# The stencil of the second pass, taken by halves of the planes instead of by direction

## The chip, the cores and the metric

The kernel runs on one core of one Trainium2 chip. The time is device time in microseconds (us) of one execution; the time before is the median of three executions, 2226.83 us (2225.8 to 2227.39).

## What is computed

The input x is 32 images of 64 channels of 128x128 pixels in float32, 2048 planes in all. Two layers are applied, and each adds its result to its input:

```
x = x + hartley_conv(_gn(x), weights1)     # layer 0
x = x + sobel(_gn(x))                      # layer 1
sobel: gx = conv(x, kx), gy = conv(x, ky)  # 3x3, depthwise, zero padding
       sqrt(gx*gx + gy*gy + 1e-8)
_gn:   mean and variance over pairs of channels
```

The first layer is a two-dimensional Hartley transform of each plane, cut to 20x20 modes, mixed over the channels by weights1, and transformed back. The change is in the second layer's Sobel stencil.

## The kernel before

Image rows lie on the 128 partitions, planes and columns on the free axis. Pass 1 reads x and computes the modes; a mixing stage combines them over the channels; pass 2 (function `pass2`) reads x again, adds the inverse transform, takes the Sobel magnitude and writes the output. Only pass 2 is touched.

Pass 2 runs 256 steps of 8 planes, written out in the program one after the other (`over_steps`). A step is numbered r here; the steps come in 8 pairs of tiles of 32 steps each. The 8 planes of a step are two halves, h = 0 and h = 1, of 4 planes (512 elements of the free axis). Each engine has its own list of instructions in program order, and they meet only at semaphores. In step r they do this:

- TensorE: the inverse transform for later steps (`second_axis`, line 1134, for r + 4, and `first_axis`, line 1146, for r + 3); then it waits for `lo_ready`, that is for GpSimd's p_lo of step r, and does the stencil (line 1154): 16 matmuls of 512 columns, in four groups of four. `across(h)` makes the horizontal gradient of half h in PSUM bank 0 of `g_ps[h]`, `down(h)` the vertical one in bank 1 of `g_ps[h]`. In 11 of 32 steps, except in the last pair, `transposes` (line 1120, up to four matmuls) for the next pair of tiles stand between the second and the third group. `second_axis` of the step after waits for their copy by VectorE (line 1301).
- ScalarE: `copy_v` for r + 4 (line 1216), `high` for r + 1 (line 1210, the high part of the stencil's input), four squares (`square_across`, line 1223, from PSUM to the SBUF tile gx2, and `square_down`, line 1229, in place), in the first 8 steps of a pair one copy of coefficients for the next pair (lines 1246 to 1252, in the second of these steps also `corners`, line 1257), and then four square roots (`roots`, line 1235, two for each half), which write their result over bank 1 of `g_ps[h]`.
- VectorE: `finish` of step r - 1 (line 1336, four instructions, two for each half, which read the roots in bank 1 and add them to x), `centre` for r + 3 (line 1308), a copy of transposed coefficients where there is one, and `add` of both halves (line 1314, the sum of the squares, written to bank 1).
- GpSimd: `low` for r + 1 (line 1088) and `neighbours` for r + 3 (line 1083).
- SyncE: stores each half when it is finished, and loads the step 8 later into the slot.

What orders the work around the change are the waits that free the PSUM banks:

```
def across(i, r, h):  pe.wait_ge(squared_across, at(i, r) * 2 + h - 1)
def down(i, r, h):    pe.wait_ge(finished[h], at(i, r))
```

So `across(h)` of step r needs the square of `across(h)` of step r - 1 (the bank has been read), and `down(h)` of step r needs `finish(h)` of step r - 1 (the roots in the bank have been used). `roots(h)` waits for `add(h)`, and stands in ScalarE's list behind all four squares and the coefficients' copy of its step.

Of the kernel before, what the change touches and what calls it, by code (L numbers as in the profile page):

```python
# [967 lines left out]
def pass2(nc, sb, ps, sem, mat, x_p, out_p, mats, xpad, modes, groups, corner, mscale, x_in):  # L968

    ctx = ExitStack()  # L970
    with ctx:  # L971
# [53 lines left out]
        def over_steps(step):  # L1025

            for n in range(ALL):
                step(n // PERIOD, n % PERIOD)

        def at(i, r):  # L1030

            return i * PERIOD + r

        def before(i, r, n):

            return at(i, r) < n

        def beyond(i, r):

            return at(i, r) >= ALL  # L1040

        def pair_of(i, r):
            return i * (PERIOD // PSTEPS) + r // PSTEPS

        def group(i, r):

            g = r % PSTEPS - T_STEP
            return g if 0 <= g < TGRP and not beyond(i, r - r % PSTEPS + PSTEPS) else None
# [5 lines left out]
        @block.sync  # L1054
        def _(sp):
            def store(t, r):

                for q in range(2):
                    sp.wait_ge(finished[q], t * PSTEPS + r + 1)
                    sp.dma_start(out_p[:, planes_of(t, r, q), :], x_of(xpad, r % XSTEPS)[:, 4 * q:4 * q + 4, :])\  # L1060
                        .then_inc(stored[r % XSTEPS], 16)

            def load_next(t, r):
                sp.wait_ge(stored[r % XSTEPS], (t * (PSTEPS // XSTEPS) + r // XSTEPS + 1) * 32)
                u = r + XSTEPS
                load_step(sp, xpad, x_p, t + u // PSTEPS, u % PSTEPS, x_in[r % XSTEPS])

            for n in range(ALL):
                store(n // PSTEPS, n % PSTEPS)
                if n + XSTEPS < ALL:  # L1070
                    load_next(n // PSTEPS, n % PSTEPS)
            for slot in range(XSTEPS):
                sp.wait_ge(stored[slot], ALL // XSTEPS * 32)
# [37 lines left out]
        @block.tensor  # L1111
        def _(pe):
            def transposes(i, r, g):

                t = pair_of(i, r) + 1
                if g == 0:
                    pe.wait_ge(coef_ready, 2 * t + 2)
                pe.wait_ge(v_out, at(i, r) + 5)
                for j in range(4 * g, min(4 * g + 4, NB)):
                    mm = nc.tensor.transpose(t_ps[:, j - 4 * g, :], coef[:, j].rearrange("p q k -> p (q k)"), mat("ident"))  # L1120
                mm.then_inc(pe_t, 1)

            def second_axis(i, r, after_group=None):
                if after_group is not None:
                    pe.wait_ge(coef_out, (pair_of(i, r) + 1) * TGRP + after_group + 1)
                if not before(i, r, 1):
                    pe.wait_ge(v_out, at(i, r))
                if at(i, r) == PSTEPS:
                    pe.wait_ge(cleared, 5)
                for m in range(2):  # L1130
                    p0 = r % PSTEPS * 4 + 2 * m
                    for q in range(2):
                        k = slice(64 * q, 64 * q + NB)
                        mm = nc.tensor.matmul(  # L1134
                            v_ps[:, q, m, :],
                            coef_t[k, r // PSTEPS % 2, p0:p0 + 2, :].rearrange("k p j -> k (p j)"),
                            mat("basis")[k, :], start=True, stop=True)
                mm.then_inc(pe_v, 1)

            def first_axis(i, r):  # L1140
                pe.wait_ge(v_out, at(i, r) + 1)
                if not before(i, r, 1):
                    pe.wait_ge(centred, at(i, r))
                for e in range(2):
                    k = slice(64 * e, 64 * e + NB)
                    mm = nc.tensor.matmul(y_ps[:, e], mat("basis")[k, :], v_sb[k, r % 2], start=True, stop=True)  # L1146
                mm.then_inc(pe_y, 1)

            SMOOTH, SMOOTH_NEG, DIFF = range(3)

            def direction(i, r, h, axis, taps):
                todo = [(p, m, o) for m, o in taps for p in (p_hi, p_lo)]
                for n, (p, m, o) in enumerate(todo):
                    mm = nc.tensor.matmul(g_ps[h][:, axis], stencil[:, m, :],  # L1154
                                          p[:, r % 2, 4 * h:4 * h + 4, o:o + W],
                                          start=n == 0, stop=n == len(todo) - 1)
                return mm

            def across(i, r, h):
                if not before(i, r, 1):  # L1160
                    pe.wait_ge(squared_across, at(i, r) * 2 + h - 1)
                direction(i, r, h, 0, [(SMOOTH_NEG, 0), (SMOOTH, 1)]).then_inc(pe_across, 1)

            def down(i, r, h):
                if not before(i, r, 1):
                    pe.wait_ge(finished[h], at(i, r))
                direction(i, r, h, 1, [(DIFF, 0), (DIFF, 1)]).then_inc(pe_down, 1)

            pe.wait_ge(coef_ready, 2)
            for g in range(TGRP):  # L1170
                if g >= len(tile0_ps):
                    pe.wait_ge((tile0_out, tile0_act)[g % 2], (g - len(tile0_ps)) // 2 + 1)
                for j in range(4 * g, min(4 * g + 4, NB)):
                    mm = nc.tensor.transpose(tile0_ps[g % len(tile0_ps)][:, j - 4 * g, :],  # L1174
                                             coef[:, j].rearrange("p q k -> p (q k)"), mat("ident"))
                mm.then_inc(pe_t, 1)
            pe.wait_ge(coef_out, TGRP)
            second_axis(0, 0)
            second_axis(0, 1)
            pe.wait_ge(setup, 1)  # L1180
            first_axis(0, 0)
            second_axis(0, 2)
            first_axis(0, 1)
            second_axis(0, 3)
            first_axis(0, 2)

            def step(i, r):
                if not beyond(i, r + 4):
                    second_axis(i, r + 4, group(i, r - 1) if r else None)
                if not beyond(i, r + 3) and not before(i, r, 1):  # L1190
                    first_axis(i, r + 3)
                pe.wait_ge(lo_ready, at(i, r) + 1)
                across(i, r, 0)
                across(i, r, 1)
                if group(i, r) is not None:
                    transposes(i, r, group(i, r))
                down(i, r, 0)
                down(i, r, 1)
                if before(i, r, 1):
                    first_axis(i, r + 3)  # L1200

            over_steps(step)

        @block.scalar
        def _(act):
# [13 lines left out]
            def square_across(i, r, h):  # L1219
                act.wait_ge(pe_across, at(i, r) * 2 + h + 1)  # L1220
                if not before(i, r, 1):
                    act.wait_ge(added, at(i, r) * 2 + h - 1)
                nc.scalar.activation(gx2[:, h], g_ps[h][:, 0].rearrange("p n w -> p (n w)"), ACT.Square)\  # L1223
                    .then_inc(squared_across, 1)

            def square_down(i, r, h):
                act.wait_ge(pe_down, at(i, r) * 2 + h + 1)
                f = g_ps[h][:, 1].rearrange("p n w -> p (n w)")
                nc.scalar.activation(f, f, ACT.Square).then_inc(squared_down, 1)  # L1229
# [24 lines left out]
            def corners(t):  # L1254

                act.wait_ge(coef_main, t * 2 + 2)
                nc.scalar.activation(coef[:, 0, :, 0], corner[:, bass.ds(2 * t, 2)], ACT.Copy).then_inc(coef_ready, 1)
# [14 lines left out]
            def step(i, r):  # L1272
                if not beyond(i, r + 4):
                    copy_v(i, r + 4)
                if not beyond(i, r + 1):
                    high(i, r + 1)
                square_across(i, r, 0)
                square_across(i, r, 1)
                square_down(i, r, 0)
                square_down(i, r, 1)  # L1280
                n = r % PSTEPS - COEF_STEP
                if 0 <= n < 8 and not beyond(i, r - r % PSTEPS + PSTEPS):
                    if n == 0:
                        act.wait_ge(pe_t, (pair_of(i, r) + 1) * TGRP)
                    coefficients(pair_of(i, r) + 1, n // 2, n % 2)
                    if n == 1:
                        corners(pair_of(i, r) + 1)
                roots(i, r, 0)
                roots(i, r, 1)
# [101 lines left out]
```

## Time and profile before

| | |
|---|---|
| median of 3 executions | 2226.83 us |
| profiled execution, its own time | 2226.79 us |
| its span, first to last instruction | 2225.0 us |
| granted TensorE clock, mean | 0.988 of full speed |
| TensorE matmuls busy | 2155.2 us (97%) |
| ScalarE busy | 1959.5 us (88%) |
| VectorE busy | 1775.3 us (80%) |
| GpSimd busy | 1601.1 us (72%) |

The span is that of one profiled execution; some 1.8 us of the device time lie outside it. Pass 2 takes its last two thirds. A busy share says how much of the span an engine's records cover, and not that the engine could do no more: the ends of matmuls are modelled, and their records overlap. In the tables of the trace PE is TensorE's matmuls and PEld its weight loads, DVE is VectorE, ACT ScalarE, POOL GpSimd and SP SyncE.

### The profile page before, as it was taken

To read this page: it belongs to the slowest core of one execution; us is meant where nothing else is said; L and a number is where in the kernel's file an instruction comes from. 1 tells how busy PE (TensorE), PEld (TensorE's weight loads), DVE (VectorE), ACT (ScalarE), POOL (GpSimd) and SP (SyncE) were. 2 spreads that over 40 slices of the span, in tenths; PEclk is the share of its full clock that TensorE was granted. 3 is DMA by queue.
4 is the path that set the end of the run, shared out by engine and by line. 5 is a ranking of instruction groups with operands and counts; after the bars stand their busy time and mean duration, and the time that the engine had idled before them with its cause. 6 is when DMAs were issued, how large, how long until landed. Compare 5 with 4: busy or idle time off the path is not lost.

```text
span 2225.0 us, 55005 instructions
## 1 busy us (share of the span) xinstructions
PE 2155.2 (97%) x20520; PEld 1574.7 (71%) x20520; DVE 1775.3 (80%) x2711; ACT 1959.5 (88%) x3688; POOL 1601.1 (72%) x923
## 2 busy tenths in 40 slices
PE   5999999999998599999999999999999999999998
PEld 4888888888887466666666666666666666666665
DVE  4889898898984668778878877877877887887777
ACT  5999899998984388999999899899899989989998
POOL 4777777777762287777777777777777777777776
PEclk9999999999998799999999999999999999999999
DMA  7877777777763346666666666566666666666664
GB/s 212 221 211 214 211 212 211 212 214 215 214 182 74 77 138 182 183 191 188 183 196 190 177 188 199 176 190 191 187 188 190 184 184 189 192 181 189 190 195 137
DMA packets 808227, 414.77 MB, mean 186 GB/s; under 512 B 20784, under 2 KB 807216, under 8 KB 807344
## 3 DMA queue, kind: packets, MB, share of 16 engines
q1 hardware_dynamic: 807984, 411.43, 64.5%
q8 instruction: 164, 2.69, 0.5%
q14 instruction: 79, 0.65, 0.1%
HBM read 277.13 MB, written 134.22 MB: 185 GB/s over the span
## 4 chain that ended last, share of the span: by engine, by line
PE 64%; ACT 0%; DVE 0%; issue 0%; POOLq 0%; POOL 0%; DVEq 0%; ACTq 0%
PE g_ps L1154 45%; PE y_ps L1146 10%; PE v_ps L1134 7%; PE v_ps L1120 1%; ACT coef_t L1264 0%; DVE xbuf L1308 0%; PE g_ps L1174 0%; POOLq L971 0%; POOL p_lo L1088 0%; DVE g_ps L1314 0%; ACT g_ps L1229 0%; ACT p_hi L1210 0%; ACT g_ps L1235 0%; ACT v_sb L1216 0%; DVE coef L1324 0%
## 5 line engine op out<-in xcount | busy, mean ns | idle before, releaser
L1154 PE MATMUL g_ps<-p_hi,stencil 128*128 128x512 f32 x2048 | 850.7, 415 | 2.5 <-POOL p_lo L1088 2.5
L1088 POOL TENSOR_TENSOR p_lo<-pairs,p_hi 128x1032 fp32r<-128x1032 f32 x256 | 617.0, 2410 | 307.7 <-ACT p_hi L1210 307.7
L1154 PE MATMUL g_ps<-p_lo,stencil 128*128 128x512 f32 x2048 | 817.5, 399 | 0.0
L1154 PEld LDWEIGHTS g_ps<-p_hi,stencil 128*128 128x128 f32 x2048 | 386.6, 189 | 276.8 <-POOL p_lo L1088 141.3
L1314 DVE TENSOR_TENSOR g_ps<-gx,g_ps 128x512 f32<-128x512 f32 x512 | 350.8, 696 | 251.6 <-ACT g_ps L1229 251.0
L1083 POOL TENSOR_TENSOR pairs<-xbuf 128x1032 f32<-128x1032 f32 x256 | 488.0, 1907 | 35.3 <-DVE xbuf L1308 15.5
L1336 DVE SCALAR_TENSOR_TENSOR xbuf<-xbuf,rows,g_ps 128x256 f32<-128x256 f32 x1024 | 440.0, 478 | 37.1 <-ACT g_ps L1235 28.4
L1154 PEld LDWEIGHTS g_ps<-p_lo,stencil 128*128 128x128 f32 x2048 | 387.1, 189 | 81.8
L332 POOL TENSOR_TENSOR m_lo<-xbuf,m_hi 128x512 fp32r<-128x512 f32 x256 | 305.7, 1194 | 188.6 <-ACT m_hi L446 188.5
L1235 ACT ACTIVATE g_ps<-g_ps,rows 128x256 f32<-128x256 f32 x1024 | 408.4, 447 | 24.8 <-DVE g_ps L1314 5.6
L1229 ACT ACTIVATE g_ps<-g_ps 128x512 f32<-128x512 f32 x512 | 304.7, 600 | 89.7 <-PE g_ps L1154 88.8
L537 DVE TENSOR_REDUCE rows<-square 128x1024 f32 (+1 forms) x256 | 310.9, 1214 | 78.2 <-ACT square L478 77.3
L1308 DVE TENSOR_TENSOR xbuf<-xbuf,y_ps 128x1024 f32<-128x1024 f32 x256 | 311.0, 1215 | 13.7 <-PE y_ps L1146 13.7
L403 PEld LDWEIGHTS t_ps<-first_sb,xbuf 128*64 128x64 f32 x8192 | 250.8, 138 | 70.4 <-issue 70.4
L403 PE MATMUL t_ps<-first_sb,xbuf 128*64 128x64 f32 x8192 | 268.5, 224 | 23.0 <-DMA second_sb<-second 23.0
L1223 ACT ACTIVATE gx<-g_ps 128x512 f32<-128x512 f32 x512 | 281.2, 617 | 0.9 <-PE g_ps L1154 0.8
L1210 ACT ACTIVATE p_hi<-pairs 128x1032 fp32r<-128x1032 f32 x256 | 276.9, 1082 | 2.1 <-POOL pairs L1083 2.1
L478 ACT ACTIVATE square<-xbuf 128x1024 f32<-128x1024 f32 x256 | 268.0, 1047 | 0.0
L1146 PE MATMUL y_ps<-v_sb,mats_sb 41*128 41x512 f32 x1024 | 265.4, 595 | 2.0 <-DVE xbuf L1308 2.0
L446 ACT ACTIVATE m_hi<-xbuf 128x512 fp32r<-128x512 f32 x256 | 163.4, 639 | 54.2 <-PE z_ps L414 54.0
L1134 PEld LDWEIGHTS v_ps<-mats_sb,coef_t 41*128 41x128 f32 x2048 | 135.7, 188 | 99.2 <-issue 96.2
L482 ACT ACTIVATE tmodes<-t_ps 128x328 f32<-128x328 f32 x256 | 193.9, 757 | 0.0
(131 smaller groups left out, 2288.3 us busy)
## 6 DMA issues: line engine op xcount, KB each, us to landing
xbuf<-x SPq DMA_DIRECT2D x256, 512.0 KB, 5.2
xbuf<-x SPq DMA_DIRECT2D x512, 256.0 KB, 3.1
out<-xbuf SPq DMA_DIRECT2D x512, 256.0 KB, 2.7
wmix<-weights SPq DMA_DIRECT2D x8, 800.0 KB, 12.7
second_sb<-second SPq DMA_DIRECT2D x1, 1230.0 KB, 8.4
mats_sb<-mats SPq DMA_DIRECT2D x1, 832.0 KB, 6.7
first_sb<-first SPq DMA_DIRECT2D x1, 32.0 KB, 5.8
```

Of the source, the lines that this page charges most:

```text
L332: nc.gpsimd.tensor_tensor(x_lo[:, g, :, 1:65], xbuf[:, k % SLOTS, HALF * g:HALF * (g + 1), 64:], x_hi[:, g, :, 1:65].bitcast(FP32), ALU.su ...
L403: mm = nc.tensor.matmul(t_ps[n % T_BANKS][side, p, :], xbuf[:, k % SLOTS, HALF * g + p, side], first[:], start=True, stop=True)
L537: nc.vector.tensor_reduce(rows[:, 1, bass.ds(i, 1), p0:p0 + HALF], square[:, g], axis=AX.X, op=ALU.add).then_inc(summed, 1)
L1083: nc.gpsimd.tensor_tensor(pairs[:, r % 2, :, 0:W + 1], plane[:, :, 0:W + 1], plane[:, :, 1:W + 2], ALU.add).then_inc(paired, 1)
L1088: nc.gpsimd.tensor_tensor(p_lo[:, r % 2, :, 0:W + 1], pairs[:, r % 2, :, 0:W + 1], p_hi[:, r % 2, :, 0:W + 1].bitcast(FP32), ALU.subtract) ...
L1146: mm = nc.tensor.matmul(y_ps[:, e], mat("basis")[k, :], v_sb[k, r % 2], start=True, stop=True)
L1154: mm = nc.tensor.matmul(g_ps[h][:, axis], stencil[:, m, :], p[:, r % 2, 4 * h:4 * h + 4, o:o + W], start=n == 0, stop=n == len(todo) - 1)
L1229: nc.scalar.activation(f, f, ACT.Square).then_inc(squared_down, 1)
L1235: a = nc.scalar.activation(f, f, ACT.Sqrt, bias=EPS_SOBEL, scale=groups[:, 0, bass.ds(group_planes(i, r, h, k), 1)])
L1308: V.tensor_tensor(xs, xs, y_ps[:], ALU.add).then_inc(centred, 1)
L1314: V.tensor_tensor(f, gx2[:, h], f, ALU.add).then_inc(added, 1)
L1336: v = V.scalar_tensor_tensor(xs, xs, groups[:, 1, bass.ds(group_planes(i, r, h, k), 1)], g_ps[h][:, 1, 2 * k:2 * k + 2], ALU.add, ALU.add)
```

## The change

TensorE's four groups of the stencil and ScalarE's four squares change places. The instructions, their operands and their semaphores stay the same in number and kind; the counts in the waits too.

```diff
                 pe.wait_ge(lo_ready, at(i, r) + 1)
                 across(i, r, 0)
-                across(i, r, 1)
+                down(i, r, 0)
                 if group(i, r) is not None:
                     transposes(i, r, group(i, r))
-                down(i, r, 0)
+                across(i, r, 1)
                 down(i, r, 1)
...
-                square_across(i, r, 0)
-                square_across(i, r, 1)
-                square_down(i, r, 0)
-                square_down(i, r, 1)
+                for h in range(2):
+                    square_across(i, r, h)
+                    square_down(i, r, h)
```

The lists of VectorE, GpSimd and SyncE are as they were.

## Rows read from the trace of the kernel before

**Rows 1.** The page of the kernel before, busy times of the engines.
```profile
PE 2155.2 (97%) x20520; PEld 1574.7 (71%) x20520; DVE 1775.3 (80%) x2711; ACT 1959.5 (88%) x3688; POOL 1601.1 (72%) x923
```

**Rows 2.** Chain of waits, 1490 to 1580: start, length in us, what.
```profile
1500.40 0.65 PE v_ps L1134 x8
1501.05 0.86 PE y_ps L1146 x4
1501.91 3.99 PE g_ps L1154 x16
...
1507.40 3.95 PE g_ps L1154 x16
...
1555.17 0.65 PE v_ps L1134 x8
...
1564.25 0.44 PE v_ps L1120 x4
```

**Rows 3.** Waits, 790 to 2215: total us, times, longest.
```profile
PE y_ps L1146 <- DVE xbuf L1308: 1.0, 1, 1.0
```

**Rows 4.** Timeline, a plain step: start, length, engine, line, operation.
```profile
1505.49 0.41 PE L1154 MATMUL g_ps<-p_lo,stencil 128*128 128x512 f32 x1
...
1505.93 0.58 ACT L1229 ACTIVATE g_ps<-g_ps 128x512 f32<-128x512 f32 x1 [0.34 <-PE g_ps L1154]
...
1506.43 1.73 ACT L1235 ACTIVATE g_ps<-g_ps,rows 128x256 f32<-128x256 f32 x4
1506.62 0.70 DVE L1314 TENSOR_TENSOR g_ps<-gx,g_ps 128x512 f32<-128x512 f32 x1 [0.23 <-ACT g_ps L1229]
...
1507.27 1.80 DVE L1336 SCALAR_TENSOR_TENSOR xbuf<-xbuf,rows,g_ps 128x256 f32<-128x256 f32 x4
...
1507.33 0.50 PE L1154 MATMUL g_ps<-p_hi,stencil 128*128 128x512 f32 x1
...
1508.38 0.41 PE L1154 MATMUL g_ps<-p_hi,stencil 128*128 128x512 f32 x1
```

**Rows 5.** Timeline of VectorE, 1424.8 to 1428.
```profile
1424.49 0.87 DVE L1336 SCALAR_TENSOR_TENSOR xbuf<-xbuf,rows,g_ps 128x256 f32<-128x256 f32 x2
```

**Rows 6.** Timeline of ScalarE, two steps with coefficients.
```profile
1511.88 0.62 ACT L1246 ACTIVATE coef<-modes,mscale 128x400 f32<-128x400 f32 x1
1512.40 1.53 ACT L1235 ACTIVATE g_ps<-g_ps,rows 128x256 f32<-128x256 f32 x4
...
1517.38 0.62 ACT L1246 ACTIVATE coef<-modes,mscale 128x400 f32<-128x400 f32 x1
...
1518.14 1.52 ACT L1235 ACTIVATE g_ps<-g_ps,rows 128x256 f32<-128x256 f32 x4
```

**Rows 7.** Groups of instructions by line, 790 to 2215.
```profile
L1246 ACT ACTIVATE coef<-modes,mscale 128x400 f32<-128x400 f32 x14 | 8.7, 619 | 0.0
...
L1257 ACT ACTIVATE coef<-corner 128x2 f32<-128x2 f32 x7 | 1.4, 206 | 0.2
```

**Rows 8.** Timeline, the last four steps.
```profile
2200.35 0.50 PE L1154 MATMUL g_ps<-p_hi,stencil 128*128 128x512 f32 x1
...
2202.69 2.41 POOL L1088 TENSOR_TENSOR p_lo<-pairs,p_hi 128x1032 fp32r<-128x1032 f32 x1 [0.61 <-ACT p_hi L1210]
...
2205.15 0.50 PE L1154 MATMUL g_ps<-p_hi,stencil 128*128 128x512 f32 x1 [0.78 <-POOL p_lo L1088]
...
2205.49 0.43 PE L1154 MATMUL g_ps<-p_lo,stencil 128*128 128x512 f32 x1
...
2210.16 0.50 PE L1154 MATMUL g_ps<-p_hi,stencil 128*128 128x512 f32 x1 [0.95 <-POOL p_lo L1088]
...
2214.99 0.51 PE L1154 MATMUL g_ps<-p_hi,stencil 128*128 128x512 f32 x1 [0.81 <-POOL p_lo L1088]
```

**Rows 9.** Timeline of the fill, from VectorE to TensorE.
```profile
790.11 1.22 DVE L1308 TENSOR_TENSOR xbuf<-xbuf,y_ps 128x1024 f32<-128x1024 f32 x1 [5.78 <-PE y_ps L1146]
...
791.48 1.13 PE L1146 MATMUL y_ps<-v_sb,mats_sb 41*128 41x512 f32 x4 [0.97 <-DVE xbuf L1308]
```

## The prediction, made before the run

> **What bounds the kernel now.** I read the page first, then the chain of waits in pass 2, then the timeline step by step. The page has TensorE busy for 97% of the span and ScalarE for 88% [rows 1], which doesn't yet say which of the two sets the end. Within pass 2 the chain of waits is TensorE alone: 0.65 us of `second_axis`, 0.86 of `first_axis`, 3.99 of stencil, and again from the start [rows 2]. Ten steps from 1500.40 to 1555.17 take 54.77 us, so a step without transposes lasts 5.48 us; eight of these ten carry a coefficient copy on ScalarE and are no longer than the others. Transposes add their 0.44 us [rows 2] and a few hundredths. In all of 790 to 2215 a TensorE matmul idled for one wait on VectorE, of 1.0 us, in the fill [rows 3]. So every wait in front of the stencil is met in time now, except in the last steps, where `second_axis` and `first_axis` are gone and TensorE waits for p_lo [rows 8].
>
> Two things follow. An order that removes a wait has nothing to remove here, since TensorE's own work sets the step. And an order that moves a wait forward costs nothing until the slack is used up. The question is how much slack `down(0)` has.
>
> **The loop through the first half.** `down(0)` of step r + 1 needs bank 1 of `g_ps[0]`, which `finish(0)` of step r frees. `finish(0)` needs the roots of half 0, and those stand on ScalarE behind `square_down(1)` of step r, the last square in the old order and in the new one. The path, beginning at the last stencil matmul of step r, at 1505.49:
> - to `square_down(1)`: 1505.93, 0.44 us [rows 4].
> - to the first root: 1506.43, 0.50 [rows 4].
> - to `finish(0)`: 1507.27, 0.84 [rows 4]. The second `add` begins at 1506.62 and gives VectorE free at the same 1507.27, so both causes of this start tie, and an earlier first `add` doesn't move it.
> - `finish(0)` is two instructions, 0.87 us together [rows 5].
> - from VectorE's end to TensorE. I have 0.15 from a VectorE end at 791.33 to a matmul at 791.48 [rows 9], and 0.05 from GpSimd's end at 2205.10 to a matmul at 2205.15 [rows 8]. I take 0.10, halfway, since neither row is a `finish`.
>
> The bank is free at 1507.27 + 0.87 + 0.10 = 1508.24. In the old order `down(0)` is the ninth matmul of the stencil. The first began at 1507.33 and the fifth at 1508.38 [rows 4]; the first gap after a change of work is 0.34 (2205.15 to 2205.49) [rows 8], so the others are (1.05 - 0.34) / 3 = 0.237 us, and the ninth is at 1509.33. The old slack is 1.09 us.
>
> **What the change does to it.** `down(0)` becomes the fifth matmul, at 1508.38. The slack falls to 0.14 us. It is also a loop: from `down(0)`'s first matmul to `down(1)`'s last are now 11 gaps instead of 7. If TensorE really has to wait, its first gap is 0.34, so this part is 0.34 + 10 x 0.237 = 2.71, and the whole loop is 2.71 + 0.44 + 0.50 + 0.84 + 0.87 + 0.10 = 5.46 us, against a step of 5.48. Without a wait it is 5.36.
>
> The Trainium skill, TensorE: Matmul & The Clock Gate, section Step-by-step: what each phase is for, says that the engine can pull a weight load ahead of matmuls in flight. Were that so across the wait too, the 0.10 of the restart would go; the restarts in the last steps show the 0.34 gap [rows 8], and I go by them. By the rule the sum below would be 56 x 0.10 = 5.6 us smaller.
>
> Plain steps, then: no cost (taken), by 0.02 to 0.12 us of margin. Steps with transposes: these stand between the second and the third group before and after, 0.44 us inside the loop and 0.44 us inside the step, so the same margin and no cost. Their own wait, for `v_out`, and VectorE's copy of them come at the same place as before, 8 matmuls into the stencil.
>
> Steps with a coefficient copy: it stands on ScalarE between `square_down(1)` and the roots, and takes 0.52 us there, from 1511.88 to 1512.40 [rows 6]. The loop becomes 5.46 + 0.52 = 5.98, which is 0.50 over the step. So TensorE waits about 0.5 us in front of `down(0)` in the step after each. Behind the waiting group are `across(1)`, `down(1)` and the next step's inverse transform, so the whole step moves. Before the change this 0.52 was covered by the slack of 1.09. ScalarE itself is nearly full in these steps (from roots to roots 1512.40 to 1518.14, 5.74 us, with the corner [rows 6]), but with a step of 5.98 it gets time back. There are 8 such steps for each of 7 pairs (14 copies on line 1246, a quarter of all, and 7 corners [rows 7]): 56. The one with the corner has 1518.14 - 1517.38 = 0.76 instead of 0.52 [rows 6], 0.24 more. The initial margin (0.12) and the first restart (0.10) cancel. Each pair: 8 x 0.50 + 0.24 = 4.24; seven pairs: 29.7 us.
>
> The bounds of that price per step: below, 0.05 us for the signal and no restart give 5.26 + 0.05 + 0.52 = 5.83, or 0.35 each, 21 us with the corners; above, 0.15 for the signal gives 0.55, 32.5 us.
>
> Last steps: their stencils begin at 2200.35, 2205.15, 2210.16 and 2214.99 [rows 8], 4.80, 5.01 and 4.83 apart, under the loop's 5.46. The change adds 0.66 + 0.45 + 0.63 = 1.7 us (0 to 2).
>
> Other parts of the edit. `across(1)` comes later, and its bank was read by a square of the step before: slack of microseconds, nothing. `down(1)` stays the last group, its `finish(1)` ends at 1507.27 + 1.80 = 1509.07 [rows 4] and it starts after 12 matmuls, past 1510.2: nothing. ScalarE's squares follow TensorE's new order, so none waits longer than its group; the last is where it was. `add(0)` gets its operands about half a microsecond earlier, and VectorE then idles before `add(1)` instead, as its list is fixed. `high`, `low` and `neighbours` stand where they did, p_lo is in time for every stencil but the last ones now, and in a longer step its slack grows. SyncE's queue has the same transfers in the same order, and they hang on `finish`.
>
> **Sum.** 29.7 + 1.7 = 31.4 us on the profiled 2226.79, which agrees with the median of 2226.83: 2258 us.
>
> **Rivals.**
> A. The plain steps wait as well. For it: the margin of 0.02 with a restart in the loop is below what I can add up from six rows, and with 0.15 us for the signal the loop is 5.51. Against it: without a wait the loop is 5.36, and a phase that once fits stays. Each plain or transposing step would cost 0.03 to 0.10, about 200 of them 6 to 20 us: 2264 to 2278, about 2270. Chance 0.23.
> B. The coefficient steps cost less, as the restart is free and the signal quick: 0.35 each, 2248, down to 2243 if the last steps lose nothing and the first waiting step of each pair uses its margin. Chance 0.14.
> C. Not slower. One mechanism: the stencil's matmuls come closer together when two groups in turn write the two banks of one half. A step without transposes has 3.99 or 3.95 of stencil in the chain [rows 2], so the gap isn't quite fixed. To pay for 31 us over 4096 matmuls it must fall by 7.7 ns of 237; from there on the change is not slower. Against it: that difference is 0.04 us in a step, 10 us if all 256 steps gained it. Taken to its end it gives 2227 or a little under. Chance 0.05.
> D. The change doesn't do what it says, as the wait that decides is another (p_lo, or the second `add`): then TensorE runs as before, 2227; I give it 0.03.
>
> **How the numbers follow.** Forecast 0.55, A 0.23, B 0.14, C 0.05, D 0.03. A measurement here can tell about 0.2%, 4.5 us, from no change. The forecast, A and B are slower; C and D share 0.05 for the same and 0.03 for faster. The range takes the lower end of B and A's upper end with 4 us for its loop: 2242 to 2282.
>
> **What would show it.** In the chain of waits after: steps of about 5.98 us while lines 1246 to 1252 are at work, 5.48 elsewhere, and 5.92 to 5.96 with transposes. Among the waits: TensorE's line 1154 for VectorE's line 1336, some 50 to 60 times, 0.3 to 0.6 us each, in front of the fifth matmul of the stencil. In all plain steps the fifth matmul at 0.237 us after the fourth; if it is at 0.3 or more there, A holds. ScalarE's `square_down(1)` still 0.44 after the last matmul. The prediction is wrong if TensorE never waits for line 1336, if `finish(0)` no longer begins 0.84 after the first root, or if p_lo is what TensorE waits for.

## The result, and the profile after

The changed kernel takes 2251.4 us (median of 4, 2250.6 to 2252.6) against 2226.4 us: 1.0112 of the time before, 95% interval 1.0100 to 1.0125. It is slower by 25 us, 1.1%. The profiled execution has a span of 2250.8 us against 2225.0.

TensorE still leads, with a share one point lower than in [rows 1], and a wait on VectorE's `finish` (line 1335 now) stands in front of the stencil (columns: group and count, busy and mean ns, idle time before it with its releaser):

```profile
PE 2169.7 (96%) x20520; PEld 1567.9 (70%) x20520; DVE 1771.5 (79%) x2711; ACT 1968.6 (87%) x3688; POOL 1601.6 (71%) x923
...
L1154 PE MATMUL g_ps<-p_hi,stencil 128*128 128x512 f32 x2048 | 857.6, 419 | 13.9 <-DVE xbuf L1335 10.7
```

The waits of pass 2 in the changed kernel, 790 to 2245 (total us, times, longest); [rows 3] was the only one of TensorE's matmuls on VectorE before:

```profile
PEld g_ps L1154 <- DVE xbuf L1335: 40.0, 62, 1.1
...
PE g_ps L1154 <- DVE xbuf L1335: 10.7, 44, 0.7
```

The weight load in front of the stencil's fifth matmul waits 62 times for `finish`, and 44 times it lasts so long that the matmuls run dry. Of the 62, 56 are the steps behind a copy, 4 are the last four steps and 2 are plain steps; in these steps, and in no others, the sixth matmul follows the fifth after 0.34 us instead of 0.23 to 0.24. The chain of waits in two neighbouring steps with a coefficient copy, and where it is TensorE alone again (start, length, what):

```profile
1533.96 3.10 PE g_ps L1154 x12
1537.08 0.58 ACT g_ps L1229
1537.66 0.50 ACT coef L1248
1538.16 0.71 ACT g_ps L1235 x2
1538.88 0.02 issue
1538.90 0.88 DVE xbuf L1335 x2
1539.78 0.04 issue
1539.83 3.10 PE g_ps L1154 x12
...
1573.92 3.98 PE g_ps L1154 x16
...
1581.49 0.44 PE v_ps L1120 x4
...
1587.38 0.44 PE v_ps L1120 x4
```

Where [rows 2] has only TensorE, the chain goes from 12 matmuls of TensorE (down 0, across 1, down 1) to the last square, the copy, two roots, two `finish` instructions and back to `down(0)`. A round is 1539.83 - 1533.96 = 5.87 us. Behind the eight copy steps it is TensorE's own chain again, and the transposes at 1581.49 and 1587.38 are 5.89 apart.

For all 256 steps I took the start of each step's first stencil matmul from the timelines and summed the step lengths by kind (us; "final" is from the first to the last matmul of the final step; the time is the median; the first step, 8.7 us before and after, is left out):

| kernel | 56 behind a copy | 118 plain | 77 with transposes | last 3 | final | time |
|---|---|---|---|---|---|---|
| before | 306.8 (5.48 each) | 645.7 (5.47) | 455.3 (5.91) | 14.6 | 3.6 | 2226.4 |
| after | 331.8 (5.92) | 646.6 (5.48) | 453.0 (5.88) | 15.6 | 4.6 | 2251.4 |
| TensorE's order alone | 335.2 (5.99) | 693.8 (5.88) | 485.1 (6.30) | 16.9 | 5.3 | 2338.4 |
| ScalarE's order alone | 306.7 (5.48) | 645.8 (5.47) | 455.3 (5.91) | 14.7 | 3.6 | 2226.0 |
| after, copy between roots | 308.1 (5.50) | 646.5 | 452.9 | 15.6 | 4.6 | 2228.5 |
| after, copy behind roots | 314.2 (5.61) | 647.5 | 453.2 | 15.6 | 4.6 | 2235.6 |
| before, copy behind roots | 324.6 (5.80) | 645.5 | 455.3 | 14.6 | 3.6 | 2243.9 |
| after, down 0 first | 394.1 (7.04) | 760.4 (6.44) | 524.5 (6.81) | 22.1 | 3.6 | 2506.9 |
| halves where slack is large | 306.5 (5.47) | 646.8 | 452.7 (5.88) | 14.6 | 3.6 | 2225.3 |
| halves with transposes only, squares by halves | 306.7 (5.48) | 645.8 | 453.3 (5.89) | 14.7 | 3.6 | 2224.9 |
| halves with transposes only, squares by direction | 306.7 (5.48) | 645.8 | 483.1 (6.27) | 14.6 | 3.6 | 2254.3 |

So the change costs 25.0 us in the 56 steps behind a copy and 2.0 in the last four; plain steps lose 0.9, steps with transposes gain 2.3. Together that is 25.6 us of the 25.8 between the two spans.

### The profile page after: what moved, and what is told of

It is laid out like the page before. It is cut to its first block, busy times and chain, and to the rows that moved or that the text cites. A ratio compares the mean times of both kernels' runs of the same rounds, so it can differ in the third digit from the quotient of the medians.

```text
span 2250.8 us, 55005 instructions
## 1 busy us (share of the span) xinstructions
PE 2169.7 (96%) x20520; PEld 1567.9 (70%) x20520; DVE 1771.5 (79%) x2711; ACT 1968.6 (87%) x3688; POOL 1601.6 (71%) x923
## 3 DMA queue, kind: packets, MB, share of 16 engines
q8 instruction: 164, 2.69, 0.5%
## 4 chain that ended last, share of the span: by engine, by line
PE 58%; ACT 5%; DVE 3%; issue 0%; ACTq 0%; DVEq 0%
PE g_ps L1154 43%; PE y_ps L1146 8%; PE v_ps L1134 6%; DVE xbuf L1335 2%; ACT g_ps L1235 2%; ACT g_ps L1229 2%; PE v_ps L1120 1%; ACT coef L1250 0%; ACT coef L1252 0%; ACT coef L1248 0%; ACT coef L1246 0%; DVE xbuf L1307 0%; PE g_ps L1174 0%; DVE g_ps L1313 0%; ACT coef_t L1264 0%
## 5 line engine op out<-in xcount | busy, mean ns | idle before, releaser
L1313 DVE TENSOR_TENSOR g_ps<-gx,g_ps 128x512 f32<-128x512 f32 x512 | 360.9, 705 | 279.6 <-ACT g_ps L1229 279.6
L1229 ACT ACTIVATE g_ps<-g_ps 128x512 f32<-128x512 f32 x512 | 308.1, 602 | 83.0 <-PE g_ps L1154 83.0
L1223 ACT ACTIVATE gx<-g_ps 128x512 f32<-128x512 f32 x512 | 311.4, 608 | 23.0 <-PE g_ps L1154 23.0
```

Source lines behind the costliest of these rows:

```text
L1313: V.tensor_tensor(f, gx2[:, h], f, ALU.add).then_inc(added, 1)
```

## The experiments

My theory L was the loop through the first half: `down(0)` waits for `finish(0)`, which hangs on the last square and on the coefficients' copy. The rivals were that ScalarE's order has a share (S), and that the order by halves is slower in itself (P).

**The two edits apart.** TensorE's order alone:

```diff
                 across(i, r, 0)
-                across(i, r, 1)
+                down(i, r, 0)
...
-                down(i, r, 0)
+                across(i, r, 1)
                 down(i, r, 1)
```

> TensorE's order alone is changed (across 0, down 0, transposes, across 1, down 1); ScalarE's squares stay across 0, across 1, down 0, down 1. Theory L (the loop): down(0) waits for finish(0) of the step before, and that hangs on the last square and on the coefficients' copy behind it, which stand where they did. So all of the 25 us come with TensorE's order: 2251 us (2249 to 2253). Rival S (the squares' order): ScalarE's new order holds back something, as a share of the loss is its own: clearly under 2249, and the next run above 2228.

Measured: 2338.4 us (2337.1 to 2339.3), ratio 1.0505 (1.0488 to 1.0523). Neither theory had that: this edit alone costs 112 us, over four times the whole change. Its chain of waits in a plain step:

```profile
1498.65 2.18 PE g_ps L1154 x8
1500.83 0.02 issue
1500.85 0.60 ACT gx L1223
1501.45 0.50 ACT g_ps L1229
...
1502.04 0.71 DVE g_ps L1314
1502.75 0.02 issue
1502.77 0.82 ACT g_ps L1235 x2
1503.59 0.02 issue
1503.61 0.88 DVE xbuf L1336 x2
1504.50 0.04 issue
```

There is a second branch. ScalarE's list holds the square of `across(1)` ahead of that of `down(0)`, so when TensorE makes across 1 third, the square of down 0 waits for it, though down 0 is done (1500.85, 1501.45). The first `add` starts only at 1502.04, and the roots of half 0 behind it at 1502.77. From the first matmul after the wait the round is 8 matmuls 2.18, two squares, `add` 0.71, two roots 0.82, `finish` 0.88: 5.9 us in every step, not only behind a copy. My working had noted that the first `add` gets its operands earlier and had given that no weight.

ScalarE's order alone:

```diff
-                square_across(i, r, 0)
-                square_across(i, r, 1)
-                square_down(i, r, 0)
-                square_down(i, r, 1)
+                for h in range(2):
+                    square_across(i, r, h)
+                    square_down(i, r, h)
```

> ScalarE's order alone is changed (across 0, down 0, across 1, down 1), TensorE's stays by direction. The last square and the roots keep their places, so theory L expects no change: 2226 to 2227 us. Rival S expects its share of the 25 us here. It also tells whose the shorter steps with transposes are (5.88 us after, 5.91 before, 77 of them, 2.3 us): if they are here, it is the squares' order.

Measured: 2226.0 us (2225.2 to 2227.6), ratio 1.0000 (0.9990 to 1.0010): nothing, as L had it. Its steps with transposes last 5.91 us, so the 0.03 us gained there belong to TensorE's order. Together: the squares' order is free where TensorE goes by direction, and worth 87 us (2338.4 - 2251.4) where it goes by halves. Rival S is right that this order matters, with the other sign: it saves.

**The copy taken out of the loop.** Nothing is left out; the copy moves behind the roots of half 0:

```diff
+                roots(i, r, 0)
                 n = r % PSTEPS - COEF_STEP
...
-                roots(i, r, 0)
                 roots(i, r, 1)
```

> The changed kernel, with the coefficients' copy (and the corner) of ScalarE moved from ahead of the roots to between the roots of half 0 and those of half 1. Nothing is left out. Theory L: the 0.52 us leaves the loop through half 0, which falls from 5.91 to 5.40 us, under the 5.48 of a step, so the 25 us of the 56 coefficient steps go; left are about 2 us in the last steps, less 2.3 for steps with transposes: 2225 to 2229 us. Half 1 has 1.1 us of slack for the 0.52 and the corner's 0.76. Rival P (the order itself is slower, through the banks or through p_lo, and most of all where ScalarE is full): 2245 us or more, as ScalarE does the same work.

Measured: 2228.5 us (2226.9 to 2229.9), ratio 1.0011 (1.0001 to 1.0021). The timeline of it, a step with a copy, and what is left in all of pass 2 of TensorE's matmuls waiting for `finish`:

```profile
1521.60 0.83 ACT L1235 ACTIVATE g_ps<-g_ps,rows 128x256 f32<-128x256 f32 x2
...
1522.31 0.64 ACT L1248 ACTIVATE coef<-modes,mscale 128x361 f32<-128x361 f32 x1
...
1522.47 0.87 DVE L1335 SCALAR_TENSOR_TENSOR xbuf<-xbuf,rows,g_ps 128x256 f32<-128x256 f32 x2
...
1522.79 0.85 ACT L1235 ACTIVATE g_ps<-g_ps,rows 128x256 f32<-128x256 f32 x2
```

```profile
PE g_ps L1154 <- DVE xbuf L1335: 2.0, 3, 0.7
```

`finish` of half 0 starts at 1522.47, 0.87 after the roots, while ScalarE is at the copy. The 56 steps are at 5.50 us, and TensorE's matmuls ran dry 3 times instead of 44. The 25.0 us of these steps were the copy's place in the loop; rival P falls.

Moved behind all four roots instead:

```diff
+                roots(i, r, 0)
+                roots(i, r, 1)
                 n = r % PSTEPS - COEF_STEP
...
-                roots(i, r, 0)
-                roots(i, r, 1)
```

> The changed kernel, with the coefficients' copy moved behind all four roots. Theory L: as with the copy between the roots, 2225 to 2229 us; ScalarE's copy_v and high of the next step begin when they did before. Rival P: 2245 us or more. If this one is faster than the one between the roots, half 1 had less slack than 1.1 us.

Measured: 2235.6 us (2234.7 to 2235.8), ratio 1.0043 (1.0028 to 1.0057), outside what both had. ScalarE's timeline in two of its copy steps:

```profile
1176.67 1.75 ACT L1235 ACTIVATE g_ps<-g_ps,rows 128x256 f32<-128x256 f32 x4
1178.34 0.65 ACT L1250 ACTIVATE coef<-modes,mscale 128x400 f32<-128x400 f32 x1
...
1182.29 1.75 ACT L1235 ACTIVATE g_ps<-g_ps,rows 128x256 f32<-128x256 f32 x4
1183.96 0.65 ACT L1250 ACTIVATE coef<-modes,mscale 128x400 f32<-128x400 f32 x1
```

From roots to roots ScalarE takes 5.62 us, and it is at work all that time but for 0.11 us inside the roots. The four roots are 1.75 us instead of 1.53 [rows 6]: the third one waits for the second `add`, a time that the copy fills when it stands ahead. I read this as ScalarE being the bound, and not half 1's slack, as I had offered. That is argued and not shown: in 1165 to 1185 the chain of waits of this run is nearly all TensorE, whose weight loads still wait 61 times for `finish` in pass 2 (21.8 us; the matmuls 4 times, 2.3 us). In the last of the copy steps the fifth matmul comes 0.04 us late and the sixth after the restart's 0.34. ScalarE's late roots and TensorE's restart both stand in the 5.61, and no run parts them.

ScalarE as the bound was tried on the order by direction, with the same move (the diff just shown) in the kernel before:

> The kernel before, with the coefficients' copy moved behind all four roots. In the changed kernel that gave 2235.6 us, with ScalarE at work without a gap in steps of 5.61 us: straight behind the last square the roots of half 1 wait for the second add, and the four take 1.75 us instead of 1.52, a wait that the copy fills where it stands ahead of them. Theory F (ScalarE is full): the order by direction makes no difference, the 56 steps last 5.61 again, 2226.4 + 56 x 0.13 = 2233.7 us (2231 to 2236). Rival G: those 7 us belonged to the order by halves and its small slack, and with the old order the time is 2226 to 2228.

Measured: 2243.9 us (2243.2 to 2245.6), ratio 1.0079 (1.0062 to 1.0096). G falls. F has the engine right, as the chain of waits in these steps runs over ScalarE and the first `add` alone, and the independence from the order wrong. Timeline:

```profile
1183.96 1.12 ACT L1229 ACTIVATE g_ps<-g_ps 128x512 f32<-128x512 f32 x2
...
1184.70 1.29 DVE L1314 TENSOR_TENSOR g_ps<-gx,g_ps 128x512 f32<-128x512 f32 x2 [1.47 <-ACT g_ps L1229]
1185.43 1.54 ACT L1235 ACTIVATE g_ps<-g_ps,rows 128x256 f32<-128x256 f32 x4 [0.35 <-DVE g_ps L1314]
```

ScalarE is late, so both squares of down run back to back (1183.96), the first `add` comes 0.74 behind them, and the roots stand idle for 0.35 us until it is done. TensorE waits too, but for p_lo, which comes late because ScalarE does. A step is 5.8 us, against 5.6 with the order by halves, where the first `add` is over by then. It looks like the second branch again, without a wait for `finish`; since the two kernels differ in TensorE's order as well, that is read from the timeline and not shown by a run of its own.

**The arithmetic of the loop.** TensorE with down 0 ahead of across 0, four matmuls more in the loop:

```diff
-                across(i, r, 0)
                 down(i, r, 0)
+                across(i, r, 0)
```

> The changed kernel with TensorE's down 0 ahead of across 0 (down 0, across 0, transposes, across 1, down 1). Theory L, the loop through finish(0): from the first matmul of down(0) to the last of down(1) are 15 gaps (0.34 + 14 x 0.237 = 3.66 us), then 0.44 to the last square, 0.50 to the roots, 0.84 to finish, 0.88 for it, 0.04 to TensorE: 6.36 us in a plain step, 6.89 with a coefficient copy, 6.80 with transposes, against 5.47, 5.48 and 5.91. 118, 56 and 77 steps: 105 + 79 + 68 and some 5 in the last steps give 2483 us (2470 to 2495). Rival W: what costs is a restart of TensorE at a wait, some 0.45 us each wherever it is met; then every step loses that and the time is about 2340 us.

Measured, in one execution only: 2506.9 us, above the range expected. Its chain of waits in a plain step:

```profile
1203.35 4.03 PE g_ps L1154 x16
1207.38 0.02 issue
1207.40 0.59 ACT g_ps L1229
1208.00 0.03 issue
1208.02 0.02 DVEq L1311
1208.04 0.04 issue
1208.09 0.70 DVE g_ps L1313
1208.79 0.84 DVE xbuf L1335 x2
1209.62 0.14 issue
1209.76 4.02 PE g_ps L1154 x16
```

A round is 1209.76 - 1203.35 = 6.41 us for the 6.36 expected; typical steps with a copy and with transposes are 6.92 and 6.84 for 6.89 and 6.80. The signal to TensorE takes 0.14 here. The same chain shows the tie that I had read into [rows 4]: it passes through the second `add` (1208.09), not through the roots. W, one price for each restart, would have been 2340. The other 24 us: 0.04 us in each of some 250 steps is 10, and the rest fits what TensorE's clock did, below.

**The halves where they cost nothing.** TensorE by halves except behind a copy and in the last four steps (squares by halves everywhere):

```diff
                 across(i, r, 0)
+                halves = not (1 <= r % PSTEPS <= 8 and at(i, r) < ALL - PSTEPS) and at(i, r) < ALL - 4
-                down(i, r, 0)
+                down(i, r, 0) if halves else across(i, r, 1)
...
-                across(i, r, 1)
+                across(i, r, 1) if halves else down(i, r, 0)
```

> The changed kernel, with TensorE's order by direction in the 56 steps behind a coefficient copy and in the last 4; by halves in the other 196. ScalarE's squares are by halves everywhere. Theory L: the loss belongs to those 60 steps alone; the others are as long as before (5.48 us) or, with transposes, 0.03 us shorter (2.3 us in all): 2224 to 2226 us. Rival A, that plain steps lose as well: above 2228.

Measured: 2225.3 us (2223.2 to 2226.3), ratio 0.9993 (0.9984 to 1.0002). With all 25 us gone while 118 plain steps keep the new order, the loss sits in the 60 steps.

Two kernels have the halves in the 77 steps with transposes alone. This is the edit of the second, made to the changed kernel; the first is the kernel before with the same order of TensorE:

```diff
+                halves = group(i, r) is not None
-                down(i, r, 0)
+                down(i, r, 0) if halves else across(i, r, 1)
...
-                across(i, r, 1)
+                across(i, r, 1) if halves else down(i, r, 0)
```

The two differ only in ScalarE's squares: by direction,

> The kernel before, with TensorE's order by halves in the 77 steps with transposes alone, and ScalarE's squares by halves in none. Theory L with the second branch that the run with TensorE's order alone showed (across 1, its square, the square of down 0, the first add, the roots): with ScalarE's squares by direction these steps last 6.30 instead of 5.91 us: 2226.4 + 77 x 0.39 = 2256 us (2252 to 2260). Rival: with waits met in time in the steps between, the first branch decides and the steps last 5.88, 2224 us.

which measured 2254.3 us (ratio 1.0122, 1.0105 to 1.0139), as expected, with these steps at 6.27 us; and by halves,

> The changed kernel, with TensorE's order by halves in the 77 steps with transposes and by direction in all others; ScalarE's squares by halves everywhere. Theory L: waits are met in time, since with the squares by halves the first add is early, and these steps last 5.88 instead of 5.91 us: 2224 us (2223.5 to 2225), the fastest of all. If the first add isn't what made the run with ScalarE's squares by direction in these steps slow (2254 us), it is slow here too.

which measured 2224.9 us (2223.2 to 2225.4), ratio 0.9991 (0.9982 to 1.0000), at 5.89 us. The 29 us between the two are the second branch. The last kernel has the lowest median of all, 2 us under the kernel before, and its interval ends at no change.

## Why the prediction was right, and where not

The forecast was 2258 us in a range of 2242 to 2282, a loss of 31.4; measured are 2251.4 and 25.0.

- What bounds: TensorE's own work, all waits met, no gain to be had from a shorter wait. Nothing contradicts it: ScalarE's order alone moved nothing, and no kernel here gained beyond its interval.
- The loop through `finish(0)` with the copy in it, in 56 steps: right, shown by the copy between the roots. Its terms from start to start, in the round from 1533.96 to 1539.83 (rows below): 2.69 us to the last matmul (I had 2.71), 0.43 to the last square (0.44), 0.50 for the square (0.50), 0.48 for this copy (0.52), 0.84 from the roots to `finish` (0.84), 0.88 for `finish` (0.87) and 0.05 for the signal to TensorE (0.10). They add up to 5.87 for the 5.98.
- The signal is the term that was mis-sized. I took 0.10, halfway between 0.15 [rows 9] and 0.05 [rows 8], and it is 0.05 at the fifth matmul: some 3 us in 56 steps. The copy of this round is a short one; over all seven copies of a pair without a corner it is 0.52 in the mean, as I had it. The first waiting step of a pair was cheaper too: its fifth matmul begins 0.56 after the fourth (rows below), so 0.32 late, and with the restart's 0.10 that is 0.43 instead of 0.50. The rest are hundredths in the other terms. Measured are 25.0 us for the 29.7 of the sum, inside the bounds of 21 to 32.5.
- Rival B (2248 us) is nearer to the measured time than my forecast, and its quick signal is what the trace shows. Its other half, a free restart, is not: the 0.34 gap is there in all 62 waits. A step behind a copy lost 0.45 us in the mean, between B's 0.35 and my 0.53.
- What was to be seen: 50 to 60 waits for `finish` of 0.3 to 0.6 us; they are 62 on the weight load, of 0.65 in the mean (40.0 / 62), which counts the time that the weight loader stands idle in any step too; the fifth matmul itself is 0.3 to 0.6 us late in 55 of the 56 steps behind a copy, as forecast. The restart's 0.34 us gap is there (rows below).
- The last steps: 1.0 us in the last three and 1.0 in the final one, for 1.7.
- Plain steps at no cost, by a margin of 0.02 to 0.12: 0.9 us in 118 steps. Of the 195 steps that are neither the first, nor behind a copy, nor among the last four, 2 wait. The margin was larger than mine: in plain steps `down(0)` starts 0.24 us behind the end of `finish`, of which the signal needs 0.05. Rival A doesn't hold.
- Steps with transposes were forecast unchanged and are 0.03 us shorter, 2.3 us. They are so in every kernel with TensorE's halves and met waits. Which neighbour's work causes it was not tried and stays open.
- "`add(0)` gets its operands about half a microsecond earlier, and VectorE then idles before `add(1)` instead" is so in the changed kernel and cost the forecast nothing. But it hid a second branch: the loop has two entrances to the roots, the last square and the first `add`, and I followed one. The condition that keeps the second one harmless, "ScalarE's squares follow TensorE's new order", stood in the sentence before without a price; that the change makes both edits is why the forecast didn't suffer, and what I expected of TensorE's order alone was wrong for this reason by 87 us.

A restart in the changed kernel's timeline, at the first copy of a pair, and then ScalarE in the round of the terms above:

```profile
1527.26 0.40 PE L1154 MATMUL g_ps<-p_lo,stencil 128*128 128x512 f32 x1
...
1527.82 0.19 PEld L1154 LDWEIGHTS g_ps<-p_hi,stencil 128*128 128x128 f32 x1 [0.60 <-DVE xbuf L1335]
1527.82 0.50 PE L1154 MATMUL g_ps<-p_hi,stencil 128*128 128x512 f32 x1 [0.16 <-DVE xbuf L1335]
...
1528.16 0.39 PE L1154 MATMUL g_ps<-p_lo,stencil 128*128 128x512 f32 x1
...
1536.65 0.40 PE L1154 MATMUL g_ps<-p_lo,stencil 128*128 128x512 f32 x1
...
1537.08 0.58 ACT L1229 ACTIVATE g_ps<-g_ps 128x512 f32<-128x512 f32 x1 [0.35 <-PE g_ps L1154]
...
1537.58 0.59 ACT L1248 ACTIVATE coef<-modes,mscale 128x361 f32<-128x361 f32 x1
...
1538.06 1.53 ACT L1235 ACTIVATE g_ps<-g_ps,rows 128x256 f32<-128x256 f32 x4
```

The weight load for `down(0)` idles 0.60 us and goes only when the wait is met, together with its matmul, and the next matmul is 0.34 behind. The Trainium skill (TensorE: Matmul & The Clock Gate, Step-by-step: what each phase is for) has the engine pull weight loads ahead of matmuls in flight. The trace agrees within a run of matmuls, where a load starts a matmul early (at 1535.94 for the matmul at 1536.18). In all 62 waits for `finish` the load behind the unmet wait was not pulled past it. The 5.6 us that the prediction would have taken off by this rule bring its loss to 25.8 us, near the 25.0 measured, but by luck: the 0.34 gap that they take away is there each time.

The Trainium skill (Perfetto Trace Analysis, DVE / Act Engine Instruction) puts the signal's way behind the end that the profile reports. The trace agrees: 0.04 to 0.06 us between the end of `finish` and TensorE's start where it waits in the changed kernel, and 0.14 where `down(0)` comes first, in records that show nothing in between.

## What to carry to other kernels

Before a producer is moved forward, follow the buffer it needs round the whole loop and count what stands in it, on the slowest kind of step too: 1.09 us of slack hid a 0.52 us copy, 0.14 did not. Where two engines run through the same items in fixed lists, price each list alone and both together: TensorE's list alone cost 112 us, ScalarE's alone nothing, both 25. The dear pairing was TensorE by halves with ScalarE by direction. Work that nothing waits for soon, like the copy here, goes where its engine's list has a wait to fill (2228.5 us between the roots of half 0 and those of half 1), not ahead of what the loop waits for (2251.4) and not behind everything (2235.6).

## What the runs showed of the hardware

In the kernel with down 0 first, TensorE's matmuls idle for `finish` about 1 us in every step (261.1 us in 255 waits). Some steps are then far longer than the loop explains, as the one from 1230.21 to 1238.61, 8.40 us. Busy times of the engines in stretches of it (stretch and its length in us, busy time and count of PE, PEld, DVE, ACT and POOL, granted clock, DMA share and rate):

```profile
1223.00:1230.00 7.00, 5.51 (x28) 3.68 (x28) 4.04 (x8) 5.68 (x13) 4.33 (x2) 1.00 0.35 99
...
1231.00:1234.50 3.50, 3.50 (x10) 2.77 (x9) 0.98 (x1) 1.45 (x3) 2.98 (x2) 0.53 0.55 163
1235.00:1238.00 3.00, 2.24 (x16) 1.00 (x14) 1.41 (x4) 2.65 (x7) 0.82 (x1) 1.00 0.57 162
```

From 1231 to 1234.5 the granted clock is 0.53 of full in the mean, so nearly all of it at the lower level of 1.2 GHz, and the matmuls are 0.43 us apart instead of 0.237. The step ahead of it, from 1223.07, was the one with the corner, 7.14 us long, with TensorE busy for 5.51 of 7.00 us (first row). In the whole kernel 75 matmul gaps lie between 0.36 and 0.5 us, 7 in the changed kernel and 4 in the kernel before; at 0.19 us each the 71 more than before make 13.5 us, which with the 0.04 us per step comes to the 24 us above the expectation. The granted clock falls eight times between 1230 and 2488, and in the changed kernel not once from 787 to 2247. A wait on TensorE can so cost more than its length; the waits of the changed kernel, up to 0.7 us of idle matmuls, did not come to that, nor did those of TensorE's order alone (33.4 us in 148 waits, against 261.1 us). The kernel with down 0 first was measured once, so how far its clock varies from one execution to the next isn't known.
